# Eight-core adaLN block: a factored first stage, 64-row scores and values, and new instruction orders

## The chip, the cores and the metric

The kernel runs on all 8 cores of one Trainium2 chip (two dies of four cores). Two cores share one of the four batch entries; each computes three of its four tiles of 128 tokens, with its own copy of all weights and nothing exchanged. The metric is the device time in microseconds of the slowest core.

## What is computed

Cut to what matters, for each batch entry (512 tokens, width 128):

```python
mod = silu(c) @ wmod                     # sa, ca, ga, sb, cb, gb, each 128 wide
h = layernorm(x) * (1 + ca) + sa
x = x + ga * attn1(h)                    # random features: 16 heads of 8, 64 features each
h = layernorm(x) * (1 + cb) + sb
x = x + gb * six_layers(h)

def attn1(h):                            # q, k, v = h @ W.T + b
    logits = k @ W0 - 0.5 * sum(k * k)   # per head, 512 x 64
    alpha = softmax(logits over tokens and features)
    N, D = alpha.T @ v, sum(alpha over tokens)
    phi = softmax(q @ W0)
    return (phi @ N) / (phi @ D + 1e-6) @ Wo.T + bo

for each of six layers:                  # 16 heads of 64, window of 32 tokens
    q, k, v = shift(x) @ Wqkv;  q, k = rotary(l2norm(q)), rotary(l2norm(k))
    x = x + (softmax(mask(q @ k.T * 8)) @ v) @ Wo      # a window sees itself and the one before it
    x = x + (a * gelu(gate)) @ W2 + b2   # a, gate = layernorm(shift(x)) @ W1 + b1
```

All matmuls of values are float32: TensorE makes two passes of each, and a pass is one record of the profile. Transposes and the bfloat16 mask take one pass.

## The kernel before

The kernel has two blocks, one after the other: `attention1_block` (the first stage) and `layers_block`. In both, each engine has its own list of steps and works it off in order; semaphores tie the lists together. PSUM banks are handed out by two rings of four (`Ring`): `emptied` waits until a bank was read, `filled` until it was written, `free` until its former use was read.

**First stage.** One list, `FIRST`, serves all engines. The input is normalised (VectorE), turned (TensorE), scaled to hT (ScalarE), and projected to kT and qT. Key logits of tile t and head half c are one matmul on 64 rows (L516), copied by ScalarE (L278), with their maximum over features taken by VectorE (L358); query logits likewise (L524, L365, L370) and then exp and four transposes. After all keys the head maximum is taken over partitions (head_max, head_spread), subtracted from the key logits by VectorE and GpSimd (L395, L245), exp by ScalarE (L287). k_sum multiplies all 16 heads' weights with all values in 16 wide passes (L548), k_turn turns the result back (L559), k_norm sums D. q_num, q_back, ctx_turn and out give the output. Before any of this VectorE waits at L324 for the whole of the constants, to cast the identity and the mask, and only then copies the modulation (L332), which hT needs. SyncE issues the loads: x, the identity, `att` in two pieces (577 KB and 576 KB), the other constants (648 KB), the bias rows, then the weights of layers 0 and 1.

**Layers.** A unit m is tile t = m % 3 of layer l = m // 3. `TURN` holds one list for each engine; (kind, lag, i) in turn n means step `kind` of unit n - lag, part i. A unit passes through: x_turn (transpose, L1032; ScalarE writes xT); qk 0 to 3 and v 0, 1 (six products of 128x128 with 128x512, L1039, into PSUM); ScalarE squares qk (L828); VectorE rotates (L937, L940, two multiplications into u1 and u2) and sums squares (norm, L913), floor, root on ScalarE (Ln, Exp), newton (L923 to L930, rs); GpSimd adds (rope_add, L770) and multiplies by rs (scale, L775); rope turns q and k (L1048), ScalarE writes them to qBD (L857) and kT (L861). scores i covers windows 2i and 2i+1: a mask matmul (L1055) and 16 matmuls (L1060). qBD is block-diagonal: for each head pair and window the 64 rows of one head stand beside zeros, so that a matmul on 128 rows gives 64 output rows for two heads. Then max, shift (VectorE), exp (ScalarE), sum (VectorE), over (GpSimd), probs (transposes, L1070), copies to the block-diagonal pBD (L876, L877), values i (16 matmuls, L1085), oT (L883), out_w (L1096), x1w (L969), f_shift (L1104, L1107), f_stats (L974 to L981), GpSimd's f_root (L784), f_apply (L986, L987), f_turn (L1113), gate and value (L1120) with GELU, down (L1127).

The value rows take a way of their own. ScalarE copies v half p from PSUM to vb (L843). SyncE moves them to vp, in which each window stands below the one before it, so that 64 keys of a window lie on 64 partitions. That is one transfer of 32 rows by 2 KB for each window and each of its two places:

```python
for p in range(2):
    tr.emptied(sp, "v", m, p)
    ...
    for j in range(WPT):                       # 4 windows
        sp.dma_start(vp[64*p+WIN : 64*p+2*WIN, w0], src).then_inc(v_moved[t], 16)      # L737
        if w0 + 1 < NW:
            sp.dma_start(vp[64*p : 64*p+WIN, w0 + 1], src).then_inc(v_moved[t], 16)    # L739
```

There are `MOVES[t]` of them for a unit: 16, and 14 in the last tile of a layer. values waits until `v_moved[t]` has counted all of them, for both p. SyncE's list also issues the weight loads: load_small (rows, Wo, ffn; L607 to L609) once x of the layer before is made, and load_w (Wqkv, L601).

## Time and profile before

| | |
|---|---|
| runs shown | 457.33, 442.35, 445.39 us; median 445.39 |
| the profiled execution | 443.41 us, of which the slowest core's span (first to last instruction) is 441.5 us |
| spans of the 8 cores | 436.9 to 441.5 us, mean granted TensorE clock 0.944 to 0.960 |
| busy, share of the span | TensorE 86%, VectorE 71%, ScalarE 71%, GpSimd 54%, weight loads 59% |
| matmul passes | 3846 |
| transfers | 38.4 MB, 276 of them vb to vp |

Durations below come from the profiled execution, core 1. Times are us from the start of its span; "PEclk" is the granted share of 2.4 GHz. A group's mean duration includes the tail in which the next instruction has already begun, so a run of such instructions takes less than count times mean.

### The profile page before, as it was taken

The numbers are of one execution on the slowest core, as the hardware profiler recorded it, in microseconds if no ns is written. First come the engines' busy times: TensorE is split into PE (matmuls) and PEld (weight loads), VectorE is DVE, ScalarE is ACT, GpSimd is POOL, SyncE is SP. The second block draws the span as 40 slices with busy tenths as digits, with TensorE's granted clock in tenths as the row PEclk, the third lists the DMA queues.
The fourth block names the chain that finished last, engine by engine and source line by source line (L and its number), as shares of the span: only waits on it lengthen the run. The fifth ranks groups of instructions, "written<-read, shape, count | busy, mean of one in ns | idle before, by whom it ended". The sixth has DMA issues, their size and how long they took to land. (4 is left out here: it accounts for less than half of the span.)

```text
span 441.5 us, 10776 instructions; the slowest of 8 cores (436.9 to 441.5 us)
## 1 busy us (share of the span) xinstructions
PE 378.5 (86%) x3846; PEld 261.9 (59%) x3846; DVE 313.8 (71%) x693; ACT 311.8 (71%) x574; POOL 236.3 (54%) x187
## 2 busy tenths in 40 slices
PE   1694968589999998999999999999999999998764
PEld 1242433347676675767757677575767657676663
DVE  3188557676787878778787787878778787784512
ACT  1355214447989788797987989788897978986632
POOL 6103402755856577655766656675655846665020
...
DMA packets 18053, 38.37 MB, mean 87 GB/s; under 512 B 4944, under 2 KB 6352, under 8 KB 17232
## 3 DMA queue, kind: packets, MB, share of 16 engines
...
## 5 line engine op out<-in xcount | busy, mean ns | idle before, releaser
L770 POOL TENSOR_TENSOR ts<-u 128x1024 f32<-128x1024 f32 x36 | 84.9, 2360 | 65.9 <-DVE u L940 65.5
L1039 PE MATMUL pH<-w,xT 128*128 128x512 f32 x144 | 77.7, 629 | 2.6 <-ACT xT L821 2.6
L775 POOL TENSOR_TENSOR ts<-ts,rs 128x1024 f32<-128x1024 f32 x36 | 67.7, 1902 | 10.5 <-DVE rs L930 10.5
L937 DVE TENSOR_TENSOR u<-pH,tab 128x512 f32<-128x512 f32 x72 | 49.6, 689 | 29.3 <-ACT sq L828 28.8
L781 POOL TENSOR_TENSOR pr<-pr,den 128x512 f32<-128x512 f32 x36 | 36.8, 1042 | 48.8 <-DVE den L965 48.8
L828 ACT ACTIVATE sq<-pH 128x512 f32<-128x512 f32 x72 | 42.5, 593 | 9.8 <-PE pH L1039 9.4
L940 DVE TENSOR_TENSOR u<-pH,tab 128x512 f32<-128x512 f32 x72 | 48.9, 680 | 0.0
L1048 PE MATMUL pT<-consts,ts 128*128 128x128 f32 x288 | 42.9, 285 | 5.1 <-POOL ts L775 5.1
L811 ACT ACT_TABLE_LOAD x35 | 44.9, 1283 | 0.6
L1085 PEld LDWEIGHTS pT<-pBD,vp 128*64 128x64 f32 x1152 | 37.3, 145 | 13.1 <-ACT pBD L877 9.4
L857 ACT ACTIVATE qBD<-pT 64x512 f32<-64x512 f32 x72 | 42.7, 592 | 3.3 <-PE pT L1048 2.4
L913 DVE TENSOR_REDUCE ss<-sq 128x16 f32<-128x1024 f32 x36 | 43.5, 1208 | 0.0
L1060 PEld LDWEIGHTS pH<-kT,qBD 128*64 128x64 f32 x1152 | 36.5, 138 | 10.5 <-issue 10.5
L1060 PE MATMUL pH<-kT,qBD 128*64 128x64 f32 x1152 | 41.5, 225 | 0.0
L1085 PE MATMUL pT<-pBD,vp 128*64 128x64 f32 x1152 | 39.8, 231 | 0.3 <-ACT pBD L877 0.3
L1120 PE MATMUL pT<-xnT,ffn 128*128 128x128 f32 (+1 forms) x216 | 30.0, 291 | 9.9 <-ACT xnT L889 9.9
L1048 PEld LDWEIGHTS pT<-consts,ts 128*128 128x128 f32 x288 | 33.8, 149 | 7.3 <-POOL ts L775 6.2
L1039 PE MATMUL pT<-w,xT 128*128 128x512 f32 x72 | 35.9, 595 | 0.0
L1096 PE MATMUL pT<-wo,oT 128*128 128x128 f32 x288 | 35.2, 275 | 0.7 <-ACT oT L883 0.7
L1070 PEld LDWEIGHTS pT<-consts,pr 128*128 128x128 f32 x144 | 17.7, 149 | 28.3 <-POOL pr L781 23.7
L1096 PEld LDWEIGHTS pT<-wo,oT 128*128 128x128 f32 x288 | 33.6, 192 | 0.8 <-ACT oT L883 0.8
L1120 PEld LDWEIGHTS pT<-xnT,ffn 128*128 128x128 f32 (+1 forms) x216 | 25.9, 186 | 13.3 <-ACT xnT L889 13.3
...
## 6 DMA issues: line engine op xcount, KB each, us to landing
vp<-vb SPq DMA_DIRECT2D x276, 64.0 KB, 2.0
...
consts<-in_consts SPq DMA_DIRECT2D x1, 648.0 KB, 10.9
...
```

Source lines behind the costliest of these rows:

```text
L770: nc.gpsimd.tensor_tensor(ts[:, i], u1[:, i], u2[:, i], ALU.add).then_inc(added[i], 1)
L775: nc.gpsimd.tensor_tensor(part, part, bcast(rs[:, i * H:(i + 1) * H], DH), ALU.mult)\
L811: nc.scalar.preload_act_table_set(name)
L913: nc.vector.tensor_reduce(ss[:, i * H:(i + 1) * H], sq[:, i].rearrange("p (h d) -> p h d", d=DH), AX.X, ALU.add).then_inc(norm_done[i], 1)
L937: nc.vector.tensor_tensor(u1[:, j, cols].rearrange("p (h d) -> p h d", d=DH), bank[:].rearrange("p (h d) -> p h d", d=DH), over_heads(tab[ ...
L940: nc.vector.tensor_tensor(u2[:, j, cols].rearrange("p (h s d) -> p h s d", s=2, d=DH // 2), halves_swapped(bank[:]), tab[:, l % 2, 2 * j + ...
L1039: nc.tensor.matmul(ring.bank(kind, m, i)[:], xT[:, l % 2, t * P:(t + 1) * P], w[:, l % 2, c * HALF:(c + 1) * HALF], start=True, stop=True) ...
L1048: last = nc.tensor.transpose(tr.bank(kind, m, i)[:, k * P:(k + 1) * P], ts[:, j, g], ident)
L1060: last = nc.tensor.matmul(hold.bank(kind, m, i)[64 * (w2 % 2):64 * (w2 % 2) + 64, 64 * g:64 * (g + 1)], qBD[:, m % 2, g, w2].rearrange("p ...
L1085: last = nc.tensor.matmul(block_out[64 * c:64 * c + 64, w2], vp[:, t * WPT + 2 * i + w2, (2 * j + c) * DH:(2 * j + c + 1) * DH], pBD[:, i, ...
L1096: last = nc.tensor.matmul(tr.bank(kind, m, i)[:, 0:D], oT[:, m % 2, k], wo[:, l % 2, k], start=(k == 0), stop=(k == HP - 1))
L1120: last = nc.tensor.matmul(tr.bank(kind, m, i)[0:fn, k * P:(k + 1) * P], ffn[:, l % 2, first + f0:first + f0 + fn], xnT[:], start=True, sto ...
```

## The change

The first stage is rewritten: the modulation, the key and query weights and the features come in separate, smaller loads in the order of need; each engine has a list of its own; the feature matrix is packed so that both head halves share 512 columns; the key logits are shifted by their own row's maximum on GpSimd as they come, exp follows at once, and the difference to the head's maximum is applied as a factor on the values and on the ones beside them (`weigh`); the sums over tokens are then made head pair by head pair (n_sum, 32 matmuls with 18 columns), and so is the context (q_ctx). The casts that wait for the constants move behind `rows`.

In the layers, qBD and pBD are gone: qT and pT are plain, and scores and values use matmuls on 64 rows. scores is one step for both halves and values too. root, floor and newton are made for q and k apart, and scale in four halves. ScalarE issues the weight loads in place of SyncE. All lists are new.

```diff
@@ first stage: lists
+FIRST = {
+    "tensor": [("mod", 0), ("h_turn", 0), ("proj_k", 0), ("k_logits", 0), ("k_logits", 1), ("proj_q", 0), ("k_logits", 2),
+               ("k_logits", 3), ("key_norm", 0), ("k_logits", 4), ("k_logits", 5), ("k_logits", 6), ("k_logits", 7),
+               ("q_logits", 0), ("q_logits", 1), ("proj_v", 0), ("q_logits", 2), ("q_logits", 3),
+               ("head_max", 0), ("q_turn", 0), ("q_turn", 1), ("q_logits", 4), ("q_logits", 5), ("q_turn", 2),
+               ("q_turn", 3), ("head_spread", 0), ("q_turn", 4), ("q_turn", 5), ("rows", 0), ("n_sum", 0), ("k_norm", 0),
+               ("q_ctx", 0), ("q_ctx", 1), ("ctx_turn", 0), ("q_ctx", 2), ("out", 0), ("ctx_turn", 1), ("out", 1),
+               ("ctx_turn", 2), ("out", 2)],
+    "scalar": [("h_turn", 0), ("proj_k", 0), ("key_norm", 0), ("k_logits", 0), ("k_logits", 1), ("proj_q", 0),
+               ("k_logits", 2), ("k_logits", 3), ("k_logits", 4), ("k_logits", 5), ("k_logits", 6), ("k_logits", 7),
+               ("k_exp", 0), ("k_exp", 1), ("q_exp", 0), ("q_exp", 1), ("k_exp", 2), ("q_turn", 0), ("q_turn", 1),
+               ("q_exp", 2), ("q_exp", 3), ("k_exp", 3), ("q_turn", 2), ("q_turn", 3), ("weigh", 0), ("q_exp", 4),
+               ("q_exp", 5), ("q_turn", 4), ("q_turn", 5), ("ctx_turn", 0), ("ctx_turn", 1), ("ctx_turn", 2)],
+    "vector": [("k_logits", i) for i in range(8)] + [
+               ("q_logits", 0), ("q_logits", 1), ("key_norm", 0), ("q_logits", 2), ("head_max", 0), ("q_logits", 3),
+               ("proj_v", 0), ("head_spread", 0), ("q_logits", 4), ("q_logits", 5), ("weigh", 0), ("rows", 0),
+               ("n_sum", 0), ("k_norm", 0), ("q_ctx", 0), ("q_ctx", 1), ("out", 0), ("q_ctx", 2), ("out", 1), ("out", 2)],
+}
...
@@ first stage: loads
             sp.dma_start(x0[:], a["x"]).then_inc(in_x, 16)
+            sp.dma_start(att[:, :A_BK], a["att"][:, :A_BK]).then_inc(in_m, 16)
             sp.dma_start(consts[:, :C_SHIFT], a["consts"][:, :C_SHIFT]).then_inc(in_id, 16)
-            sp.dma_start(att[:, :A_RF], a["att"][:, :A_RF]).then_inc(in_w, 16)
-            sp.dma_start(att[:, A_RF:], a["att"][:, A_RF:]).then_inc(in_rf, 16)
-            sp.dma_start(consts[:, C_SHIFT:], a["consts"][:, C_SHIFT:]).then_inc(in_c, 16)
+            sp.dma_start(att[:, A_BK:A_RF], a["att"][:, A_BK:A_RF]).then_inc(in_w, 16)
+            sp.dma_start(att[:, A_RF:A_REST], a["att"][:, A_RF:A_REST]).then_inc(in_rf, 16)
+            sp.dma_start(consts[:, C_SHIFT:C_ROT], a["consts"][:, C_SHIFT:C_ROT]).then_inc(in_c, 16)
             sp.dma_start(brow[:], a["brow"].partition_broadcast(P)).then_inc(in_b, 16)
+            sp.dma_start(att[:, A_REST:], a["att"][:, A_REST:]).then_inc(in_rest, 16)
+            sp.dma_start(consts[:, C_ROT:], a["consts"][:, C_ROT:]).then_inc(in_rot, 16)
+            load_small(sp, a, big, sems, 0)
             load_qkv(sp, a, big, sems, 0)
-            load_small(sp, a, big, sems, 0)
             load_qkv(sp, a, big, sems, 1)
...
@@ first stage: GpSimd, shift of the key logits
+                pool.wait_ge(mk_done, 2 * t + 2)
+                part = lg[:, t].rearrange("p (h f) -> p h f", f=NF)
+                nc.gpsimd.tensor_tensor(part, part, bcast(mk[:, t], NF), ALU.subtract).then_inc(k_shifted, 1)
...
@@ first stage: VectorE, factor on the values
+                elif kind == "weigh":
+                    dve.wait_ge(w_ready, 1)
+                    tr.emptied(dve, "proj_v", 0)
+                    nc.vector.tensor_tensor(vext[:], vext[:], comb[:].rearrange("p t (g k) -> p (t g) k", k=2).unsqueeze(3)
+                                            .broadcast_to([P, NT * HP, 2, DH1 + 1]), ALU.mult).then_inc(vw_ready, 1)
...
@@ first stage: TensorE
+                elif kind == "n_sum":
+
+                    pe.wait_ge(e_ready, NT)
+                    pe.wait_ge(vw_ready, 1)
                     tr.free(pe, kind, i)
+                    x = 2 * (DH1 + 1)
                     for g in range(HP):
-                        k, own = g % 4, slice(VCOLS * (g % 4), VCOLS * (g % 4 + 1))
-                        last = nc.tensor.matmul(tr.bank(kind, i)[:, VCOLS * g:VCOLS * (g + 1)],
-                                                ns[:, g // 4, k * P:(k + 1) * P], ident[:, own], start=True, stop=True)
+                        for t in range(NT):
+                            last = nc.tensor.matmul(tr.bank(kind, i)[:, x * g:x * (g + 1)], lg[:, t, g * P:(g + 1) * P],
+                                                    vext[:, t * HP + g].rearrange("p k x -> p (k x)"),
+                                                    start=(t == 0), stop=(t == NT - 1))
...
@@ layers: lists (the new ones)
 TURN = {
     "tensor": [
+        ("rope", 2, 1), ("f_shift", 3, 0), ("scores", 2, 0), ("f_turn", 3, 0), ("v", 2, 0), ("qk", 1, 0),
+        ("gate", 3, 0), ("value", 3, 0), ("qk", 1, 1), ("v", 1, 1), ("probs", 2, 1), ("probs", 2, 0),
+        ("down", 3, 0), ("rope", 1, 2), ("x_turn", 0, 0), ("values", 2, 0), ("rope", 1, 3), ("qk", 0, 3),
+        ("qk", 0, 2), ("out_w", 2, 0), ("rope", 1, 0),
     ],
     "scalar": [
+        ("f_turn", 3, 0), ("v", 2, 0), ("exp", 2, 1), ("exp", 2, 0), ("gate", 3, 0), ("qk", 1, 0),
+        ("qk", 1, 1), ("v", 1, 1), ("probs", 2, 1), ("probs", 2, 0), ("load_small", 0, 0), ("rope", 1, 2),
+        ("x_turn", 0, 0), ("root", 1, 0), ("values", 2, 0), ("values", 2, 1), ("qk", 0, 3), ("load_w", 3, 0),
+        ("rope", 1, 3), ("qk", 0, 2), ("rope", 1, 0), ("rope", 1, 1), ("root", 0, 1),
     ],
     "vector": [
+        ("floor", 1, 0), ("newton", 1, 0), ("rotate", 0, 3), ("norm", 0, 1), ("out_w", 2, 0),
+        ("f_stats", 2, 0), ("rotate", 0, 2), ("f_apply", 2, 0), ("floor", 0, 1), ("max", 1, 1), ("max", 1, 0),
+        ("shift", 1, 1), ("shift", 1, 0), ("sum", 1, 1), ("sum", 1, 0), ("newton", 0, 1), ("value", 2, 0),
+        ("rotate", 0, 0), ("down", 2, 0), ("rotate", 0, 1), ("norm", 0, 0),
     ],
     "gpsimd": [
+        ("f_root", 2, 0), ("rope_add", 0, 1), ("over", 1, 1), ("over", 1, 0), ("scale", 0, 2),
+        ("scale", 0, 3), ("rope_add", 0, 0), ("scale", 0, 0), ("scale", 0, 1), ("tables", -1, 0),
+        ("x1b", 1, 0),
     ],
     "sync": [
...
@@ layers: GpSimd
                 elif kind == "scale":
-                    rs_ready.wait(pool, m)
-                    added.wait(pool, m, i)
-                    part = ts[:, i].rearrange("p (h d) -> p h d", d=DH)
-                    nc.gpsimd.tensor_tensor(part, part, bcast(rs[:, i * H:(i + 1) * H], DH), ALU.mult)\
+                    j, hh = divmod(i, 2)
+                    rs_ready.wait(pool, m, j)
+                    added.wait(pool, m, j)
+                    part = ts[:, j, hh * HALF:(hh + 1) * HALF].rearrange("p (h d) -> p h d", d=DH)
+                    nc.gpsimd.tensor_tensor(part, part, bcast(rs[:, i * 8:(i + 1) * 8], DH), ALU.mult)\
                         .then_inc(scaled[i], 1)
...
@@ layers: ScalarE
-                    if j == 0:
-
-                        src = bank.rearrange("p (k w q) -> p k w q", k=4, q=WIN)
-                        for c in range(2):
-                            ins = nc.scalar.activation(qBD[64 * c:64 * c + 64, m % 2, 4 * hh:4 * hh + 4, :, c, :],
-                                                       src[64 * c:64 * c + 64], ACT.Copy)
-                        ins.then_inc(tr.read(kind, m, i), 1)
-                    else:
-                        nc.scalar.activation(kT[:, 4 * hh:4 * hh + 4, WIN + t * P:WIN + (t + 1) * P],
-                                             bank.rearrange("p (k c) -> p k c", c=P), ACT.Copy)\
-                            .then_inc(tr.read(kind, m, i), 1)
+                    dst = (qT[:, m % 2, 4 * hh:4 * hh + 4] if j == 0 else
+                           kT[:, 4 * hh:4 * hh + 4, WIN + t * P:WIN + (t + 1) * P])
+                    nc.scalar.activation(dst, bank.rearrange("p (k c) -> p k c", c=P), ACT.Copy)\
+                        .then_inc(tr.read(kind, m, i), 1)
...
-                    src = tr.bank(kind, m, i)[:].rearrange("p (k c q) -> p k c q", c=2, q=WIN)
-                    dst = pBD[:, i].rearrange("p (k c) h q -> p k (c h) q", c=2)
-                    nc.scalar.activation(dst[0:64, :, 0::3], src[0:64], ACT.Copy)
-                    ins = nc.scalar.activation(dst[64:P, :, 1:3], src[64:P, :, ::-1], ACT.Copy)
-                    ins.then_inc(tr.read(kind, m, i), 1)
+                        tr.filled(act, "values", m - 1, 1)
+                    nc.scalar.activation(pT[:, i].rearrange("p j c -> p (j c)"), tr.bank(kind, m, i)[:], ACT.Copy)\
+                        .then_inc(tr.read(kind, m, i), 1)
...
+                elif kind == "load_small":
+
+                    if t == OWN - 1 and l + 1 < DEPTH:
+                        x_made(act, l * OWN - 1)
+
+                        for name in ("ld_rows", "ld_wo", "ld_ffn"):
+                            act.wait_ge(sems[name], 16 * (l + 1))
+                        load_small(act, a, big, sems, l + 1)
+                elif kind == "load_w":
+
+                    if t == OWN - 1 and l + 2 < DEPTH:
+                        for c in range(4):
+                            hold.filled(act, "qk", m, c)
+                        for c in range(2):
+                            tr.filled(act, "v", m, c)
+                        load_qkv(act, a, big, sems, l + 2)
...
@@ layers: TensorE, scores
-                    for j in range(4):
-                        tr.emptied(pe, "rope", m, j)
-                    hold.free(pe, kind, m, i)
-                    nc.tensor.matmul(hold.bank(kind, m, i)[:].rearrange("p (h c) -> p h c", c=2 * WIN), identb[:],
-                                     over_heads(mask[:, int(t > 0 or i > 0)], HP), start=True, stop=True)
+                    for c in range(2):
+                        hold.free(pe, kind, m, c)
+                        nc.tensor.matmul(hold.bank(kind, m, c)[:].rearrange("p (h c) -> p h c", c=2 * WIN), identb[:],
+                                         over_heads(mask[:, int(t > 0)], HP), start=True, stop=True)
                     for g in range(HP):
-                        for w2 in (2 * i, 2 * i + 1):
+                        if g % 4 == 0:
+                            tr.emptied(pe, "rope", m, g // 4)
+                            tr.emptied(pe, "rope", m, 2 + g // 4)
+                        for w2 in range(WPT):
                             k0 = t * P + w2 * WIN
-                            last = nc.tensor.matmul(hold.bank(kind, m, i)[64 * (w2 % 2):64 * (w2 % 2) + 64,
-                                                                          64 * g:64 * (g + 1)],
-                                                    qBD[:, m % 2, g, w2].rearrange("p c q -> p (c q)"),
-                                                    kT[:, g, k0:k0 + 2 * WIN], start=False, stop=True,
-                                                    skip_group_check=True)
-                    last.then_inc(hold.full, 1)
+                            for c in range(2):
+                                own = slice(64 * c, 64 * c + 64)
+                                last = nc.tensor.matmul(hold.bank(kind, m, c)[WIN * w2:WIN * (w2 + 1), 64 * g:64 * (g + 1)],
+                                                        qT[own, m % 2, g, WIN * w2:WIN * (w2 + 1)],
+                                                        kT[own, g, k0:k0 + 2 * WIN], start=False, stop=True,
+                                                        skip_group_check=True)
+                                if g == HP - 1 and w2 == WPT - 1:
+                                    last.then_inc(hold.full, 1)
...
@@ layers: TensorE, values
+                    for c in range(2):
+                        tr.emptied(pe, "probs", m, c)
                     pe.wait_ge(v_moved[t], 16 * MOVES[t] * (l + 1))
                     if t > 0:
                         pe.wait_ge(v_moved[t - 1], 16 * MOVES[t - 1] * (l + 1))
-                    tr.free(pe, kind, m, i)
+                    for p in range(2):
+                        tr.free(pe, kind, m, p)
                     for j in range(H // 4):
-                        block_out = tr.bank(kind, m, i)[:, j * P:(j + 1) * P].rearrange("p (c w q) -> p w c q", c=2, w=2)
-                        for w2 in range(2):
+                        for w2 in range(WPT):
                             for c in range(2):
-                                last = nc.tensor.matmul(block_out[64 * c:64 * c + 64, w2],
-                                                        vp[:, t * WPT + 2 * i + w2, (2 * j + c) * DH:(2 * j + c + 1) * DH],
-                                                        pBD[:, i, 4 * j + 2 * w2 + c].rearrange("p c q -> p (c q)"),
-                                                        start=True, stop=True)
-                    last.then_inc(tr.full, 1)
+                                for p in range(2):
+                                    own, q0 = slice(64 * p, 64 * p + 64), WIN * w2
+                                    last = nc.tensor.matmul(tr.bank(kind, m, p)[64 * c:64 * c + 64, j * P + q0:j * P + q0 + WIN],
+                                                            vp[own, t * WPT + w2, (2 * j + c) * DH:(2 * j + c + 1) * DH],
+                                                            pT[own, c, j, q0:q0 + WIN], start=True, stop=True)
+                                    if j == H // 4 - 1 and w2 == WPT - 1 and c == 1:
+                                        last.then_inc(tr.full, 1)
```

## Rows read from the trace of the kernel before

**Rows 1.** Middle, by windows: length, busy of PE, PEld, DVE, ACT, POOL, clock, DMA

```profile
200.00:300.00 100.00, 94.74 (x1079) 67.57 (x1078) 79.70 (x177) 84.02 (x156) 64.73 (x52) 1.00 0.41 113
```

**Rows 2.** Two lines of TensorE: durations, first and last start

```profile
L1032 PE MATMUL pT<-consts,xr x15: 272/272/272, 114.7 to 380.4; 128*128 128x128 f32 x15
...
L1055 PE MATMUL pH<-mask,identb x36: 376/379/477, 88.4 to 415.6; 128*128 128x512 bf16 x36
```

**Rows 3.** SyncE's queue in time, unit 11: start, us, what

```profile
286.57 0.51 SPq L737 DMA_DIRECT2D vp<-vb  x1
...
295.10 0.57 SPq L737 DMA_DIRECT2D vp<-vb  x1
```

**Rows 4.** Lines of the transfers, a load's issue, the copy of v

```profile
L737 SPq DMA_DIRECT2D vp<-vb x144: 507/575/1540, 75.7 to 408.4; - x144
DMA to landing us min/median/max: 1.9/2.0/3.6
...
L607 SPq DMA_DIRECT2D rows<-in_rows x6: 565/566/736, 4.6 to 334.7; - x6
...
L843 ACT ACTIVATE vb<-pT x36: 589/595/599, 75.1 to 400.1; 128x512 f32<-128x512 f32 x36
```

**Rows 5.** TensorE in time, one turn: start, us, line, tiles, passes

```profile
233.32 2.08 PE L1085 MATMUL pT<-pBD,vp 128*64 128x64 f32 x64
...
236.26 1.95 PE L1096 MATMUL pT<-wo,oT 128*128 128x128 f32 x16
...
238.59 0.43 PE L1104 MATMUL pT<-x1w,consts 128*128 128x64 f32 x2
...
240.84 1.15 PE L1060 MATMUL pH<-kT,qBD 128*64 128x64 f32 x32
...
246.72 1.02 PE L1039 MATMUL pT<-w,xT 128*128 128x512 f32 x2
247.59 0.27 PE L1032 MATMUL pT<-consts,xr 128*128 128x128 f32 x1
```

**Rows 6.** VectorE in time, end of f_apply

```profile
240.84 0.34 DVE L987 TENSOR_SCALAR xn<-pT,mv,frs 128x64 f32<-128x64 f32 x1
```

**Rows 7.** Groups by line and shape: busy us, mean ns | idle before

```profile
L937 DVE TENSOR_TENSOR u<-pH,tab 128x512 f32<-128x512 f32 x72 | 49.6, 689 | 29.3 <-ACT sq L828 28.8
...
L857 ACT ACTIVATE qBD<-pT 64x512 f32<-64x512 f32 x72 | 42.7, 592 | 3.3 <-PE pT L1048 2.4
```

**Rows 8.** A pause of TensorE and what follows, cores 1 and 4

```profile
78.00:83.00 5.00, 0.00 (x0) 0.00 (x0) 4.27 (x9) 1.92 (x5) 3.68 (x3) 0.87 0.43 107
83.00:88.60 5.60, 5.56 (x19) 3.77 (x19) 2.72 (x4) 3.45 (x6) 4.20 (x2) 0.50 0.28 70
...
core 4: us, PE busy (x) PEld busy (x) DVE busy (x) ACT busy (x) POOL busy (x), PEclk, DMA share, GB/s
...
83.00:88.60 5.60, 4.99 (x29) 3.67 (x31) 2.99 (x5) 4.04 (x7) 4.45 (x3) 0.70 0.36 88
```

**Rows 9.** Matmuls on row halves, weight loads on column quarters, in time

```profile
22.30 1.13 PE L516 MATMUL pK<-att,kT 64*128 64x512 f32 x4
...
57.13 0.13 PEld L574 LDWEIGHTS pU<-phiT,nxt 128*32 128x32 f32 x4 [0.19 <-issue]
```

**Rows 10.** First stage and the last unit, in time

```profile
13.55 0.23 DVE L325 CAST identb<-consts 128x128 bf16<-128x128 f32 x1 [3.22 <-DMA consts<-in_consts]
...
21.18 1.28 DVE L358 TENSOR_REDUCE mk<-lg 128x8 f32<-128x512 f32 x2 [7.00 <-ACT lg L278]
...
53.06 1.86 PEld L559 LDWEIGHTS pU<-consts,ns 128*128 128x128 f32 x16 [1.63 <-ACT ns L290]
...
61.65 0.29 DVE L446 TENSOR_TENSOR cx<-pU,rd 128x128 f32<-128x128 f32 x1
...
67.09 0.47 PE L1032 MATMUL pT<-consts,xr 128*128 128x128 f32 x1 [3.46 <-DVE xr L1018]
...
427.80 2.05 PE L1096 MATMUL pT<-wo,oT 128*128 128x128 f32 x16 [0.70 <-ACT oT L883]
```

427 lines of the change are left out of this document (172 added, 255 removed).

## The prediction

> **What bounds the kernel now.** I read the windows first, then one turn of TensorE in the timeline, then SyncE's queue, then the edges. In the middle of the run TensorE is busy 94.7 of 100 us at the full clock, ScalarE 84.0, VectorE 79.7, GpSimd 64.7 [rows 1]. The layers are 18 units (6 layers, 3 tiles), and each engine repeats a written list once per unit, a "turn". The transpose of the layer input (L1032) starts at 114.7 us for unit 3 and at 380.4 for unit 17 [rows 2]: 14 turns in 265.7 us, 18.98 each. So the span of 441.5 is 67.1 (first transpose, the first stage is over) + 47.6 (units 0 to 3) + 14 x 18.98 + 61.1 (unit 17 to the end). TensorE's list is fixed, so a matmul that waits holds up every one behind it; now none waits long.
>
> **Where the change puts the tightest wait.** The value rows of a unit go from PSUM through a ScalarE copy (L843) and then through 16 small transfers (14 in the last tile of a layer) that SyncE issues one by one, and the values matmuls wait for all of them. In a unit with 14 the first is issued at 286.57 and the last at 295.10 [rows 3], and one lands 2.0 us after its issue [rows 4]. An issue takes 0.575 us, and the next follows 0.62 after its start: 16 take 15 x 0.62 + 2.0 = 11.3 us, 14 take 10.1. Some issues take up to 1.5 us [rows 4] (the unit above: 10.5 in place of 10.1). The mean over the tiles is 10.9; I add 0.7 for slow issues and 0.3 for weight loads that run beside them: 11.9 us. Now v is computed more than a turn ahead of its values, and these 12 us cost nothing.
>
> In the new list v(m,0) is at lag 2, and so is values(m), 11 places behind it in the same turn. The loop of the transfers is unchanged: it waits for half 0 before it issues anything, and half 1 comes behind. That v(m,1) is there a turn earlier helps nothing. So in every turn:
> - v(m,0) to its copy: 1.0 us for two passes of 512 columns [rows 5], 0.6 for the copy [rows 4], 0.1 between: 1.7.
> - Transfers: 11.9. Values start 13.6 us after v(m,0).
> - TensorE's own work in between is three products of 512 columns at 0.87 [rows 5], gate and value 1.4, probs, down, a rope and x_turn 2.2: 6.2 us. Beside it runs the softmax of the scores just ahead of v: two maxima, two shifts and a sum on VectorE, each of the size of a rotate half (0.69, [rows 7]), then GpSimd; behind it VectorE's newton, value, rotate and down stand before x_turn. I get x_turn about 8 us behind v(m,0), and TensorE then stands still for 5.6.
> - From values to the next v(m+1,0), all in TensorE's list: values 2.0 [rows 5], a rope 0.5, two qk 1.75, out_w 1.8 [rows 5], two ropes 0.9, so f_shift starts after 7.0. From the start of f_shift to the end of f_apply is 2.6 us now, 238.59 to 241.18 [rows 5, 6]. In the new list a rotate (two of 0.69, 1.25 as they overlap [rows 7]) stands between f_stats and f_apply, of which 0.6 lies beside GpSimd's root: 3.25. Then f_turn, 0.1. Sum 10.35. The new scores, 2.1 with f_shift, are covered by that.
> - The clock. TensorE stood still from 78.0 to 83.0 us, and over the next 5.6 us its granted clock was 0.50, 1.2 of 2.4 GHz, with 5.56 us busy; on another core it was 0.70, which is 3.4 us at 0.50 [rows 8]. Half clock costs half of such a time where TensorE sets the pace, as it does in the 7.0 us from values on. I take 3.4 us a turn: 1.7. Ends: nothing, and 2.8.
>
> Turn: 1.7 + 11.9 + 10.35 + 1.7 = 25.65 us against 18.98. The dependence closes through TensorE's list, so no slack later on gives it back.
>
> **Scores and values on 64 rows.** Now a unit has 32 scores and 32 values matmuls, two passes each, on 128 rows by 64 columns: 32 passes take 1.15 us, 64 take 2.08 [rows 5], near 29 ns a pass after the tail, two tiles at once. Afterwards it has 64 of each on 64 rows. No row shows 64 rows by 32 or 64 columns with four or eight tiles at once. Near it come the logits, on two halves of the rows: 4 passes of 512 columns in 1.13 us [rows 9], where two passes one after another take 1.02 [rows 5]; and four loads of 32 columns within 0.13 us [rows 9], so column quarters run together as well. I take both at once. A tile now starts a pass every 58 ns. Scores: 128 passes on 8 tiles, 16 x 58 = 0.95 us in place of 1.9. Values: 128 on 4 tiles, 32 x 58 = 1.9, as now. Ends: 0.95 and 1.0 at the low one; at the high one each pass at today's 29 ns, 3.7 for each part. What scores gain is lost in the wait anyway. By the Trainium skill ("TensorE: Matmul & The Clock Gate", section "Wait — 56ns, not 53.3ns?") two matmuls never start closer than about 25 ns; each part would then cost 3.2 us, an estimate from the page. The four loads within 0.13 us speak against it as a limit over several tiles.
>
> **Beside the path.** ScalarE's two split copies become whole ones: of four qBD copies of 0.59 a unit [rows 7] two are left, and likewise of pBD, 2.4 us saved; root in halves adds 0.5. It issues the loads in one turn of three, at most 0.57 each as on SyncE [rows 4], 2.3 us; behind them in its list stand rope(1,2) and x_turn, and for these TensorE waits, in the turn's empty 5.6 us. VectorE gains one more floor and newton, 1.2 us, GpSimd four half scales for two whole ones, 0.2. All this is covered by a turn of 25.65; in one of 18 it would not be, since ScalarE and VectorE would carry some 16 us each.
>
> **First stage.** Gone are VectorE's wait for all constants, 3.2 us idle up to 13.55 [rows 10], before it copies the modulation, a first load of 577 KB in one piece, the long sums, k_turn and q_back. The first key maximum is at 21.2 [rows 10]; I take 14. Then VectorE sets the pace: 8 maxima 5.1, 6 query pairs 7.9, key norm, head maximum and their waits 2.2, bias 0.8, spread and weighing 1.0: 31. The small sums are 64 passes with 128 columns of weights; 16 such loads take 1.86 us [rows 10], so 7.4: 38.4. Copies and norm 1.5, context products 48 passes, 5.6: 45.5. From the last context product to x_turn(0) is 61.65 to 67.09, 5.4 [rows 10]. So x_turn(0) at 51 in place of 67.1, 16 us less. Ends 47, and 56 with the half clock in the sums.
>
> **Sum.** 51. Then 20 to v(0,0): now the first mask of scores starts at 88.4 [rows 2], 21.3 behind x_turn(0); ends 18 and 24. Then 17 turns of 25.65, 436. Behind v(17,0): 1.7 + 10.5 (14 transfers) + values 2.0, copies 1.3, clock 1.3, and from out_w to the end 13.7 as now, 427.80 to 441.5 [rows 10]: 30.5. Span 537.5. The profiled execution took 443.41 at a span of 441.5, so 539.4; the median of the runs shown, 445.39, is 2.0 above the profiled one: **541 us**.
>
> **Rivals.**
> (a) The 64-row tiles overlap no further than two at a time: values +1.8, scores 3.7 in place of 0.95, of which the f chain covers 1.15, so +1.6. Turn 29.1, 17 turns +59: **600**. For it: no row has such small passes in such numbers. Against it: the two overlaps of [rows 9].
> (b) Faster: the transfers don't gate. Place: SyncE's queue between v(m,0) and values(m). TensorE needs 8 us there by itself; 1.7 + 15 issues + 2.0 fit into that once an issue falls below 0.29 us, now that ScalarE issues the loads. Then VectorE with its two roots sets a turn of about 18.2: 51 + 47 + 14 x 18.2 + 60 + 3.9 = **417**. Against it: 0.507 is the shortest of 144 issues [rows 4], also in units with no load near.
> (c) In between: issues of 0.4 us and no loss of clock. Turn 1.7 + 8.5 + 10.35 = 20.6, **455**. No row speaks for it.
> (d) The transfers gate as forecast, but the clock stays full: turn 23.95, **512**. Against it: the trace has no pause of 5 us without a drop.
>
> **Chances.** The forecast, with (d) at its lower side, 0.78 (its own range 500 to 575); (a) 0.11; (b) 0.06; (c) 0.05. At the low end: transfers 10.9, no loss of clock, a turn of 22.9, and the low ends of the edges, 490. At the high end (a), 600. A measurement of this kernel tells about 2% from no change. Faster by over 2%: 0.07, (b) and a little of (c); within 2%: 0.03, from (c); slower: 0.90.
>
> **What would show it.** Right: x_turn starts 25 to 26 us apart; the first values pass of a unit is released by the last landing on vp, with TensorE idle 5 to 6 us ahead of it; granted clock near 0.9 in the middle, no other engine over 70% busy; first x_turn at 51. Wrong in one step: scores wider than 1.5 us says (a); issues on vp under 0.5 us say (b) or (c); turns of 24 at clock 1.00 say (d). If x_turn starts are under 20 us apart, the argument on the transfers has failed as a whole.

## The result and the profile after

The kernel after takes **626.66 us** (median of 4 runs, 623.68 to 627.51) against 445.58 before (442.35 to 457.33): ratio 1.4106, 95% interval 1.3988 to 1.4225. I had forecast 541 us, range 490 to 600. The direction was right, the number wrong, and the time lies outside the range. In some executions the cores of one die show a lower granted clock and take longer (459.39 us of the kernel before, two cores at 0.89); the ratios here, and the times and ratios of the variants below, are of the executions without that.

Page of the profiled execution: the span, the busy time of each engine and TensorE's in 40 slices.

```profile
span 621.9 us, 15614 instructions; the slowest of 8 cores (611.7 to 621.9 us)
PE 443.4 (71%) x6210; PEld 325.2 (52%) x6210; DVE 373.7 (60%) x760; ACT 263.6 (42%) x535; POOL 238.0 (38%) x223
PE   5889763869793869794867857686838687775855
```

No engine is the bound any more (71, 60, 42, 38%). The middle by windows, core 4, against [rows 1]:

```profile
100.00:200.00 100.00, 66.87 (x1038) 49.48 (x1041) 61.98 (x119) 42.40 (x90) 45.30 (x43) 0.71 0.25 63
200.00:300.00 100.00, 77.79 (x1142) 57.59 (x1136) 60.83 (x118) 44.99 (x91) 38.10 (x35) 0.72 0.25 72
```

TensorE is busy 66.9 and 77.8 us of 100 at a mean granted clock of 0.71 and 0.72, where it was 94.74 at 1.00. The transposes of the layer input (L997 now, against [rows 2]) start 29.2 us apart on average from unit 3 (132.9) to unit 17 (541.9):

```profile
L997 PE MATMUL pT<-consts,xr x18: 272/328/473, 71.5 to 541.9; 128*128 128x128 f32 x18
```

**One turn.** TensorE in time around unit 7, the lines that answer to [rows 5]:

```profile
312.12 0.33 PE L997 MATMUL pT<-consts,xr 128*128 128x128 f32 x1
317.99 3.64 PE L1056 MATMUL pT<-pT,vp 64*64 64x32 f32 x128 [5.54 <-DMA vp<-vb]
324.83 1.95 PE L1067 MATMUL pT<-wo,oT 128*128 128x128 f32 x16
328.49 1.51 PE L1029 MATMUL pH<-kT,qT 64*32 64x64 f32 x128
330.76 1.03 PE L1004 MATMUL pT<-w,xT 128*128 128x512 f32 x2
```

The mechanism of the forecast is there: TensorE stands still for 5.54 us ahead of values (L1056), released by a transfer onto vp. In all 18 units of this core values start 0.20 us behind the last landing, and TensorE's idle time ahead of them is 5.9 us on average, 3.2 to 5.5 without weight loads beside the transfers and 8.9 to 10.6 with them. SyncE's queue, first and last of the 16 issues of this unit, against [rows 3]:

```profile
305.48 0.51 SPq L706 DMA_DIRECT2D vp<-vb  x1
...
315.76 0.59 SPq L708 DMA_DIRECT2D vp<-vb  x1
```

The first goes out as the copy of v ends (305.46), values start 2.2 us after the last issue began. And the scores are cheap: 128 passes in 1.51 us at clock 1.00, 12 ns each, if wider than the 0.95 us I had.

**What I hadn't seen.** The same turn on VectorE, GpSimd and ScalarE, around v(8,0), whose matmuls end at 331.8:

```profile
330.46 2.07 DVE L883 TENSOR_SCALAR sf<-ss 128x16 f32<-128x16 f32 x1
```

```profile
330.15 2.35 POOL L728 TENSOR_TENSOR ts<-u 128x1024 f32<-128x1024 f32 x1 [0.70 <-DVE u L905]
```

```profile
332.57 0.22 ACT L794 ACTIVATE ln<-sf 128x16 f32<-128x16 f32 x1 [4.23 <-DVE sf L883]
332.94 0.44 ACT L837 ACTIVATE xnT<-pT,ffn 128x128 f32<-128x128 f32 x1
333.28 0.59 ACT L803 ACTIVATE vb<-pT 128x512 f32<-128x512 f32 x1
```

VectorE's floor, a max over 128x16 numbers, takes 2.07 us and ends at 332.53, just behind GpSimd's rope_add (330.15 + 2.35 = 332.50). ScalarE's root waits for it, and in ScalarE's list f_turn and the copy of v stand behind root. So the copy ends at 333.87, 2.1 us after v's matmuls. In the whole run:

```profile
L883 DVE TENSOR_SCALAR sf<-ss x36: 164/1348/2072, 79.3 to 572.1; 128x16 f32<-128x16 f32 x36
```

164 ns when free, 1348 in the median; 34 of the 36 end 0.03 or 0.04 us behind the end of a rope_add. Three of the longest waits of the run, core 4 (us in total, times, longest; for values the profile names the landing in 10 of the 18 units):

```profile
ACT oT L831 <- PE pT L1056: 107.7, 18, 10.3
ACT ln L794 <- DVE sf L883: 88.7, 32, 4.3
PE pT L1056 <- DMA vp<-vb: 43.9, 10, 5.5
```

**First stage.** TensorE in time, against [rows 10]:

```profile
38.45 13.68 PE L525 MATMUL pU<-vext,lg 128*128 128x18 f32 x64
54.16 7.01 PE L544 MATMUL pU<-nxt,phiT 128*128 128x18 f32 x32 [0.45 <-DVE nxt L417]
61.26 3.44 PE L544 MATMUL pU<-nxt,phiT 128*128 128x18 f32 x16
71.45 0.47 PE L997 MATMUL pT<-consts,xr 128*128 128x128 f32 x1 [2.51 <-DVE xr L983]
```

The first transpose comes at 71.45; I had said 51, and before it was 67.09. The sums take 13.7 us where I had 7.4, the context products 10.45 where I had 5.6. And the sums begin at 38.45 where I had 31. VectorE ends the weighing at 35.78: it had waited 2.7 us for key logits and then 2.66 for head_spread (L515), whose matmuls stood behind others in TensorE's list. Ahead of n_sum in that list stands `rows` (L461):

```profile
32.25 0.22 DVE L398 TENSOR_TENSOR comb<-mks,pU 128x64 f32<-128x64 f32 x1 [2.66 <-PE pU L515]
35.03 0.75 DVE L403 TENSOR_TENSOR vext<-vext,comb 128x576 f32<-128x576 f32 x1
36.74 1.91 PE L461 MATMUL pU<-att,csilu 128*128 128x512 f32 x2
```

By windows:

```profile
25.00:30.00 5.00, 3.56 (x15) 1.73 (x16) 4.34 (x11) 4.23 (x7) 2.12 (x4) 0.68 0.13 54
...
35.00:45.00 10.00, 9.79 (x41) 8.36 (x40) 4.02 (x12) 1.71 (x3) 0.00 (x0) 0.50 0.01 2
...
55.00:65.00 10.00, 10.00 (x48) 10.00 (x49) 1.09 (x4) 0.28 (x1) 0.00 (x0) 0.50 0.00 0
```

The granted clock falls before 30 us, where TensorE is busy 3.56 of 5 us, and then stays at 0.50 (1.2 GHz) from 30 to 65, though TensorE is busy 9.8 and 10.0 of 10 us. All eight cores have it at 0.50 in the context products, seven of them in all the sums.

### The profile page after: what moved, and what is told of

The parts are those of the page before. It is cut to its first block and busy times, and to the rows that moved or that the text cites. A ratio compares the mean times of both kernels' runs of the same rounds, so it can differ in the third digit from the quotient of the medians.

```text
span 621.9 us, 15614 instructions; the slowest of 8 cores (611.7 to 621.9 us)
## 1 busy us (share of the span) xinstructions
PE 443.4 (71%) x6210; PEld 325.2 (52%) x6210; DVE 373.7 (60%) x760; ACT 263.6 (42%) x535; POOL 238.0 (38%) x223
## 5 line engine op out<-in xcount | busy, mean ns | idle before, releaser
L1056 PE MATMUL pT<-pT,vp 64*64 64x32 f32 x2304 | 66.2, 292 | 106.5 <-issue 62.6
L1056 PEld LDWEIGHTS pT<-pT,vp 64*64 64x64 f32 x2304 | 64.1, 221 | 109.9 <-issue 109.9
L728 POOL TENSOR_TENSOR ts<-u 128x1024 f32<-128x1024 f32 x36 | 84.4, 2344 | 47.1 <-issue 25.6
L1004 PE MATMUL pH<-w,xT 128*128 128x512 f32 x144 | 88.7, 730 | 0.6 <-ACT xT L780 0.6
L734 POOL TENSOR_TENSOR ts<-ts,rs 128x512 f32<-128x512 f32 x72 | 73.5, 1042 | 29.4 <-DVE rs L895 29.4
L748 POOL TENSOR_TENSOR x1b<-x1w,rows 128x128 f32<-128x128 f32 x18 | 8.2, 455 | 154.7 <-DVE x1w L934 154.7
L831 ACT ACTIVATE oT<-pT 128x512 f32<-128x512 f32 x36 | 19.5, 595 | 107.7 <-PE pT L1056 107.7
L883 DVE TENSOR_SCALAR sf<-ss 128x16 f32<-128x16 f32 x36 | 57.6, 1601 | 0.6
L1013 PE MATMUL pT<-consts,ts 128*128 128x128 f32 x288 | 51.3, 320 | 5.8 <-POOL ts L734 5.8
L1004 PEld LDWEIGHTS pH<-w,xT 128*128 128x128 f32 x144 | 32.7, 251 | 27.5 <-issue 25.7
L794 ACT ACTIVATE ln<-sf 128x16 f32<-128x16 f32 x36 | 7.8, 216 | 88.7 <-DVE sf L883 88.7
L1091 PEld LDWEIGHTS pT<-xnT,ffn 128*128 128x128 f32 (+1 forms) x216 | 29.1, 203 | 21.9 <-ACT xnT L837 19.0
```

Source lines behind the costliest of these rows:

```text
L728: nc.gpsimd.tensor_tensor(ts[:, i], u1[:, i], u2[:, i], ALU.add).then_inc(added[i], 1)
L734: nc.gpsimd.tensor_tensor(part, part, bcast(rs[:, i * 8:(i + 1) * 8], DH), ALU.mult)\
L883: nc.vector.tensor_scalar(sf[:, heads], ss[:, heads], NORM_FLOOR2, None, ALU.max).then_inc(floored[i], 1)
L1004: nc.tensor.matmul(ring.bank(kind, m, i)[:], xT[:, l % 2, t * P:(t + 1) * P], w[:, l % 2, c * HALF:(c + 1) * HALF], start=True, stop=True) ...
L1013: last = nc.tensor.transpose(tr.bank(kind, m, i)[:, k * P:(k + 1) * P], ts[:, j, g], ident)
L1056: last = nc.tensor.matmul(tr.bank(kind, m, p)[64 * c:64 * c + 64, j * P + q0:j * P + q0 + WIN], vp[own, t * WPT + w2, (2 * j + c) * DH:(2 ...
```

## The experiments

Theory T: a turn is v(m,0), its copy, 16 transfers issued one by one, values, and the way to the next v. Rival N: the new orders are slow by themselves. Where times of two variants are compared below, both were measured beside the kernel before (medians 443.7 to 445.4).

### Taking the transfers out of the turn

**v_early**

```
 tensor: - ("f_turn",3,0), ("v",2,0), ("qk",1,0)      + ("f_turn",3,0), ("qk",1,0)
         - ("qk",1,1), ("v",1,1)                      + ("qk",1,1), ("v",1,0), ("v",1,1)
 scalar: the same
```

> Edit: v(m,0) goes from lag 2 to lag 1, beside v(m,1), in TensorE's and in ScalarE's list; nothing else. Theory T (the turn of the kernel after is set by v(m,0), its copy, 16 transfers issued one by one and then values, all inside one turn): the transfers now have a whole turn, so the first values pass of a unit no longer waits for a landing, the turn falls from 29.1 us to about 20 (what TensorE's own work, the f chain and the half clock leave), and the whole from 627 to 440-490 us. Rival N (the new orders are slow by themselves: floor, root and the f chain hold each other up through the fixed lists, and the transfers only fill a gap that is there anyway): the turn stays above 25 us, the whole above 550.

Measured: 518.66 us (516.82 and 520.5), 108 less. No values step waits for a landing any more; an ordinary turn takes 21.9 us, the average is 23.5. T holds for its mechanism; the price is between the two theories' numbers: with the transfers out of the way the orders are still 3 us a turn slower than before. What stands there now, core 4:

```profile
ACT ln L794 <- DVE sf L883: 92.6, 32, 4.6
```

**half1_first**

```
-                    for p in range(2):
+                    for p in (1, 0):
                         tr.emptied(sp, "v", m, p)
```

> Edit: the loop over the two halves of a unit's transfers runs over half 1 first, whose values are in SBUF a turn earlier, then half 0. Theory T: only 8 of the 16 issues (7 of 14) stand behind the copy of v(m,0), 8 x 0.62 = 5.0 us less between that copy and values; 17 turns x 5.0 = 85 us, so about 542 us. If something else then ends last (TensorE's own work up to values, 8 us by my prediction), less: down to 3 us a turn, 575. Rival N: under 1 us a turn, 610 or more.

Measured: 512.88 us (510.93 to 514.42), 114 less, where T had 85. A one-line change of the order of SyncE's issues gives back two thirds of the loss. It gives more than its eight issues. I put the rest down to the clock, which is higher when the pauses are gone: 100 us of the middle, core 4, against 0.72 above:

```profile
200.00:300.00 100.00, 83.64 (x1350) 58.87 (x1351) 81.45 (x155) 56.26 (x118) 51.76 (x45) 0.86 0.27 71
```

Values take 2.07 us again in it (3.64 after a pause, at half clock), 1.6 us a turn.

**loads_tiny**

```
+    full = slice(None) if l < 2 else slice(0, 8)
-    sp.dma_start(big["w"][:, l % 2], a["Wqkv"][l])
+    sp.dma_start(big["w"][:, l % 2, full], a["Wqkv"][l][:, full])      (rows, wo, ffn alike)
```

> Edit: from layer 2 on the weight loads fetch 8 columns in place of all of them, same queue, places and semaphores; the layers from 2 on thus compute with old weights, and the time is read for the transfers alone. Theory C (every third turn takes 32 to 35 us in place of 27 to 28.5 because the small transfers land behind the weight loads that ScalarE issues at the same time, 15.7 to 17.6 us from first issue to last landing in place of 10.1 to 12.6): all turns now 27 to 28.5, 5 turns x 5 us less, about 602 us. Rival (the third turn is long since ScalarE waits or spends its time in issuing): under 8 us less.

Measured: 601.92 us (598.8 to 606.68), 25 less. Theory C holds: in the kernel after a turn with loads takes 32.0 to 35.5 us and the others 26.8 to 29.1; in this one all from unit 3 on take 26.3 to 28.5. (Part of it are TensorE's pauses inside scores and values, of which more below: 8.5 us a core in the kernel after, 3.4 here.) In the trace after, unit 9's last transfer is issued at 370.46 and its last landing is at 376.8, 6.3 us in place of 2.0, with ScalarE's three loads issued at 367.7 to 368.7.

### The floor and GpSimd

**floor_stt**

```
- tensor_scalar(sf, ss, NORM_FLOOR2, None, max)
+ scalar_tensor_tensor(sf, ss, NORM_FLOOR2, ss, max, max)
```

> Edit: VectorE's floor (max of 128x16 sums with a constant, 36 times, mean 1.60 us in the trace) is written as scalar_tensor_tensor with the sums as both operands, the same values. Theory P (the single-source form waits for the end of the tensor_tensor that GpSimd has running; the two-source form doesn't, as newton's first step, of the same size, takes 0.34): floor falls to 0.2-0.4 us, ScalarE's wait ahead of ln goes down from 88.7 us to under 50, v(m,0) is copied 1.5-2.3 us earlier in each turn, the whole 25 to 39 us less: 588 to 602 us. Rival (the time of floor is the wait for its own sum, or lies beside something later): floor gets short, and the whole moves by under 6 us. Third: both forms wait for GpSimd, and nothing changes.

Measured: 626.7 us (625.14 to 627.88). Nothing changed, and the floor neither:

```profile
L883 DVE SCALAR_TENSOR_TENSOR sf<-ss x36: 165/1351/2072, 79.8 to 568.1; 128x16 f32<-128x16 f32 x36
```

So P fell in this form, and the third possibility came true: both forms stand back for GpSimd.

**floor_reduce**

```
+ ss = sb("ss", [P, 2 * H, 2])        filled with NORM_FLOOR2 once; norm writes ss[..., 0]
- tensor_scalar(sf, ss, NORM_FLOOR2, None, max)
+ tensor_reduce(sf, ss, AX.X, max)
```

> Edit: norm writes its 16 sums beside a column that holds the floor, and floor is a tensor_reduce (max over the two) in place of tensor_scalar, the same values. In the run with scalar_tensor_tensor the floor still ended with GpSimd's rope_add (2.07 us at 330.5, GpSimd from 330.15 to 332.5), while norm, a tensor_reduce from SBUF, ran beside it in its usual 1.2. Theory P2 (elementwise operations of VectorE on SBUF alone stand back for GpSimd's, reductions don't): floor falls to 0.2-0.3 us, ScalarE's wait ahead of ln falls from 89 to under 50 us, v(m,0) is copied up to 2 us earlier in each turn, the whole 20 to 39 us less, 588 to 607. Rival: floor still ends with rope_add, no change. Second rival: floor gets short but v's copy doesn't come earlier, since the maxima or f_turn end as late: under 6 us.

Measured: 606.62 us (606.3 to 611.56), 20 less (18 by the ratios, 1.3697 to 1.4106), at the edge of the range of P2. The line of the floor and ScalarE's wait for it:

```profile
L885 DVE TENSOR_REDUCE sf<-ss x36: 173/182/188, 80.0 to 549.0; 128x16 f32<-128x32 f32 x36
```

```profile
ACT ln L796 <- DVE sf L885: 41.8, 21, 2.6
```

182 ns in place of 1348, at every of 36 times, with GpSimd working beside it. From the start of v(m,0) to the end of its copy a turn now takes 1.8 us, in the kernel after 2.8. The form decides: tensor_scalar and scalar_tensor_tensor wait for the end of GpSimd's running tensor_tensor, tensor_reduce doesn't. Newton's first two steps, of two inputs in SBUF and the same size, do it too in the kernel after: 0.43 and 0.97 us at the median with GpSimd beside them, 0.17 without. The Trainium skill ("SBUF — State Buffer", section "SBUF: two separate sides") has this: VectorE and GpSimd share one port pair by an exclusive lock, held for the whole instruction, and it is needed by an operation of VectorE in a two-port mode or with two SBUF inputs. By the Trainium skill's page "VectorE: DVE Perf Modes" (section "The perf-mode tier table") tensor_scalar in fp32 from SBUF runs in a doubled mode and tensor_reduce never does. The trace agrees with both in all three forms.

**v_early_floor** has both edits.

> Edit: v_early and floor_reduce together. In v_early an ordinary turn takes 21.93 us and ScalarE still waits 92 us for floor. Theory P2: without that wait the ordinary turn falls by 1 to 2.3 us, the whole from 521 to 482-504. Rival: another chain of the same length stands beside it, and the whole stays over 512. For a version faster than the kernel before (445) a turn of 17.5 us were needed; no theory gives that.

Measured: 492.17 us, from one execution and so without an interval, 26 less than v_early and inside P2's range. The trace is of another execution (500.02 us); on its core 4 (clock 0.90, v_early 0.88) ordinary turns take 18.9 to 20.0 us against 21.9, and the average from unit 3 on is 21.05 against 23.54, still over the 18.98 of before.

### Splitting the change: stage, 64 rows, orders

**new_stage**

```
 kernel before, with attention1_block, its orders and its inputs of the kernel after
```

> Edit: the kernel before with the first stage of the kernel after and nothing else of it (its layers, orders and 128-row scores and values as before). The trace of the kernel after has its first x_turn at 71.5 us, that of before at 67.1. If the stage is what its trace shows, x_turn(0) at 71 and the whole 4 us longer, 448 us. Rival, my prediction's term (51 us): what made it 71 there is the state of the clock or the rest of the change, and the whole becomes 430.

Measured: 452.92 us (449.45 to 453.52), ratio 1.0185 (1.0133 to 1.0237), 8 us longer. It is the first theory, not my term: x_turn(0) comes at 73.83 on core 4. Of the 8 some 2.4 belong to the experiment: n_sum starts at 40.8 on core 4, in the kernel after at 38.45; I put it down to the two zeroed block tiles that GpSimd must still fill for the old layers, which wasn't tried.

**warm_stage**

```
 q_turn 4 and 5, ahead of wait_ge(phi_ready):  + 4 and 1 x matmul(bank, ident, hT)
 head_max, ahead of wait_ge(mkt_ready):        + 3 x matmul(bank, ident, hT)
```

> Edit: the kernel after with eight products of 512 columns more on TensorE in the first stage, into banks that are overwritten by the next step: three ahead of head_max's wait, four and one ahead of the waits of the last two q_turns, where TensorE stands still for 2.3 us each. Theory W (the half clock from 26.8 to 78 us comes from these pauses, and the sums and context products are then slow because they begin at half clock): the granted clock stays 1.00 into n_sum, the 64 passes of n_sum take 7 to 8 us in place of 13.7 and the 48 of q_ctx 5.6 in place of 10.5, x_turn(0) comes at 60, the whole about 11 us less, 615. Rival S (the passes of 18 columns don't hold the clock up, whatever comes before them): full clock up to n_sum, half again inside it, x_turn(0) at 66 or later, the whole within 5 us.

Measured: 624.89 us (621.14 to 626.27), within 2 us. TensorE by windows, core 4, and n_sum in time:

```profile
35.00:40.00 5.00, 5.00 (x34) 3.80 (x32) 2.21 (x6) 1.48 (x3) 0.00 (x0) 1.00 0.01 3
40.00:45.00 5.00, 5.00 (x32) 5.00 (x32) 1.33 (x6) 0.00 (x0) 0.00 (x0) 0.66 0.01 2
45.00:50.00 5.00, 3.99 (x18) 3.78 (x18) 0.80 (x4) 0.00 (x0) 0.00 (x0) 0.50 0.00 0
```

```profile
37.78 10.18 PE L531 MATMUL pU<-vext,lg 128*128 128x18 f32 x64
```

The clock is full up to n_sum and falls inside it, on this core with TensorE busy 5.00 of 5 us, and it does so on all eight. The numbers are Rival S's: x_turn(0) at 67.29, the context products as slow as before. But the pauses ahead have a share in it: the sums take 10.18 us in place of 13.68, over half of what the half clock had cost them.

**fill_stage**

```
 new_stage + warm_stage's products;  n_sum: if g % 2 == 1, q_ctx: if g % 4 == 3:
+    nc.tensor.matmul(lr.bank("q_logits", 0)[:], ident, hT[:], start=True, stop=True)
```

> Edit: new_stage with the eight wide products of warm_stage and, besides, one product of 512 columns ahead of every second head group in n_sum (four) and one in every four products of q_ctx, into a bank that nothing reads any more. In warm_stage the granted clock fell from 1.00 to 0.50 inside n_sum, with TensorE busy 5.00 of 5 us. Theory S (the narrow passes are what lets the clock fall): with wide products between them it stays 1.00 to the end of q_ctx; n_sum 7.4 and four products of 0.87 = 10.9 us, q_ctx 5.6 and six of 0.87 in all = 11; x_turn(0) 7 us earlier than in new_stage (75.6 on the same core), the whole 444 to 449 in place of 453. Rival (the clock falls for the time since the start, or for load on the die, whatever the passes are): half clock at the same place as in warm_stage, and the wide products cost 1.7 us each: x_turn(0) later than 75.

Measured: 460.96 us (458.28 and 463.64), 8 more than new_stage, ratio 1.0363 (1.0231 to 1.0496) against 1.0185. Core 0 by windows:

```profile
45.00:50.00 5.00, 5.00 (x35) 4.04 (x34) 0.00 (x0) 0.00 (x0) 0.00 (x0) 1.00 0.00 0
50.00:55.00 5.00, 3.99 (x20) 2.94 (x20) 0.80 (x4) 0.00 (x0) 0.00 (x0) 0.78 0.01 3
55.00:60.00 5.00, 5.00 (x15) 3.45 (x16) 0.55 (x2) 0.00 (x0) 0.00 (x0) 0.50 0.00 0
```

With wide products between, the clock outlives n_sum on core 0 and four others (16 narrow passes in 1.85 us, 116 ns each, as I had predicted for full clock), which it did on none in warm_stage; then two waits of 0.5 us come, and it falls and stays down, wide products or not. On cores 2, 4 and 6 it falls inside n_sum already. x_turn(0) comes at 78.29 on core 0, 73.91 in new_stage. So narrow passes are a part of the cause, not all of it; what exactly holds the clock stays open, and the remedy costs more than it gives.

**old_orders**

```
 kernel after; TURN of the kernel before in all lists, the halves of root, floor, newton, scale side by side,
 scores and values one step each at the place of their first; loads on SyncE
```

> Edit: the kernel after with the orders of the kernel before in all five lists (root, floor, newton and scale in halves next to each other, scores and values as the one step that they are now, the weight loads on SyncE); first stage and 64-row scores and values stay. Theory O (the orders alone carry the loss, because v(m,0) and values share a turn): v is again more than a turn ahead, the 12 us of transfers are covered, a turn is 18 to 19.5 us, the whole 435 to 460. Rival Q (the doubled matmuls of scores and values carry a good part, by TensorE's instructions arriving late in the middle of them, 20 us in v_early, and by the dips of the clock): turn 21 or more, the whole over 480.

Measured: 508.62 us (506.95 to 511.28), ratio 1.1463 (1.1399 to 1.1526), which is 510 beside a kernel before of 445. Rival Q. The orders (with the place of the loads) carry 117 us of the loss, but 57 remain over new_stage (ratio 1.0185), which I had priced at nothing.

**values64**

```
 new_stage; - 2 steps of 32 products, 128 rows, 64 columns (pBD)
            + 1 step of 128 products, 64 rows, 32 columns, alternating between the banks p = 0, 1 (pT)
```

> Edit: the kernel new_stage with values alone on 64 rows (128 products of 32 columns in one step in place of 64 of 64 columns in two, whole copies of the probabilities on ScalarE); scores, all other steps and all orders stay as in the kernel before. In old_orders the 64-row scores and values, with root in halves and the scores as one step, cost 57 us over new_stage (510 to 453): 1.5 us in an ordinary turn and 4 to 6 in every third. Theory I (TensorE's instructions arrive late in the middle of long series of small products while weights are loaded, and each doubled series brings such pauses): values alone give pauses in every third turn of 1 to 3 us, the ordinary turn stays 18.7, the whole 458 to 470. Rival J (the price is the order: all scores in one step start the whole softmax late and no longer cover the f chain): values alone cost nothing, 453 or, as ScalarE has 1.2 us less to do, less.

Measured: 470.9 us (467.17 to 473.36), 18 more than new_stage. Both theories miss: there are hardly any pauses (one, of at most 0.84 us, on six of the eight cores), and it isn't free. TensorE in time, values and what follows, of new_stage and of values64, core 4:

```profile
200.98 2.08 PE L1050 MATMUL pT<-pBD,vp 128*64 128x64 f32 x64
203.00 1.09 PE L1013 MATMUL pT<-consts,ts 128*128 128x128 f32 x8
203.93 1.95 PE L1061 MATMUL pT<-wo,oT 128*128 128x128 f32 x16
```

```profile
204.57 2.07 PE L1053 MATMUL pT<-pT,vp 64*64 64x32 f32 x128
206.57 1.09 PE L1012 MATMUL pT<-consts,ts 128*128 128x128 f32 x8
208.45 2.02 PE L1064 MATMUL pT<-wo,oT 128*128 128x128 f32 x16 [0.79 <-ACT oT L847]
```

The passes cost the same 2.07 us. But the two banks now fill in turns and end together, so both of ScalarE's copies begin at the end of values, and out_w waits 0.79 us for the second. A turn is 0.85 us longer on average (19.05 to 19.90).

**old_tiny** is old_orders with the edit of loads_tiny.

> Edit: the kernel old_orders with weight loads of 8 columns from layer 2 on (old weights from there on, the time is read for the transfers). Theory I: the pauses inside scores and values (15 us a core) and the long third turns (24 to 26 us) go, turns are 20.3 throughout, the whole 25 to 32 us less, 480 to 485. Rival J (the third turn is long by its orders, waits for weights or tables): pauses stay or go, but the whole stays over 497.

Measured: 499.95 us (499.35 to 500.66), ratio 1.1248 (1.1134 to 1.1362), 10 less: not theory I's number, and over the 497 that J named. The third turns fall from 25.6 to 26.0 us to 21.9 to 23.6. The pauses (gaps over 0.5 us between passes of one step) fall from 15.4 us a core (mean of eight) to 12.5, not to none, the longest from 5.0 to 2.7: loads lengthen them and don't make them.

**split_far**, **split_near**

```
 old_orders;  far:  scores g 0-3, f_turn, gate, scores g 4-7, value      near: scores g 0-3, f_turn, scores g 4-7, gate
```

> Edit: old_orders with the scores in two parts in TensorE's list, head groups 0 to 3, then f_turn and gate of the unit before, then groups 4 to 7 (the masks, banks and signals as before). Theory I (an instruction packet that TensorE has not got in time, as its scores pass 256 instructions in 1.5 us): with 2.3 us of large products in the middle of them the packets keep up, the pauses inside scores and values fall from 15 us a core to under 6, in the third turns above all, the whole from 510 to about 500; against that the softmax starts 1.3 us later, which may cost up to that much a turn, 22 us. Rival K (the packets come late because the DMA engines are full, however TensorE's list is spaced): the pauses stay within 12 to 18 us, the same places in time of the loads.

> Edit: as split_far, but the second part of the scores stands between f_turn and gate. The two parts are then 0.3 us apart: by both theories the pauses stay, 12 to 18 us a core. Theory L (part of the 1.6 us that a turn of old_orders has over new_stage is the f chain, which the scores no longer cover: TensorE waits 0.55 us ahead of gate and 1.55 ahead of down): 0.55 of it goes, 17 x 0.55 = 9 us, the whole about 501. Rival: the softmax, 0.3 us later, gives it back, 510.

Measured, split_far: 530.41 us (530.35 to 533.51), ratio 1.1977 (1.1807 to 1.2146). The pauses fall from 15.4 to 8.4 us a core, more than K allows, less than I promises, and every turn gets 2.1 us longer (20.3 to 22.4), more than the 1.3 I had for the later softmax; that it is the softmax was not tried. split_near: 502.96 us (499.51 to 505.8), ratio 1.132 (1.1159 to 1.1481) against 1.1463: the direction of L, not settled at that size, and the pauses stay, 15.2 us a core. TensorE's waits, first of old_orders and then of new_stage, core 4:

```profile
PE pT L1109 <- DVE uT L971: 23.8, 18, 1.6
PE pT L1078 <- ACT oT L842: 13.3, 17, 1.2
PE pH L1040 <- issue: 12.5, 5, 3.1
```

```profile
PE pT L1092 <- DVE uT L960: 5.3, 18, 1.0
```

By these waits that is the price of the 64-row part with the old orders: 18.5 us ahead of down, which the scores no longer cover, 13 for the late copies of values, 12.5 of pauses inside scores; the other 13 of the 57 lie in the third turns and the clock, and are not taken apart.

## Why the prediction was wrong

- **What bounds the kernel, and where the new wait is**: right. The order of the queue, the release by the last landing and TensorE's idle time (5 to 6 us forecast, 5.9 on average, though of two groups, 3.2 to 5.5 and 8.9 to 10.6, so that the average fits in part by luck) are as forecast, and moving v or half of the issues out takes 108 and 114 us away. Of the 85.7 us that the forecast fell short 20 lie in the first stage, 58 in the 17 turns and 4 in the tail.
- **First stage, 51 us**: three terms failed. "VectorE sets the pace: 31" left out what VectorE waits for and what stands ahead of n_sum in TensorE's list; the sums began at 38.45, the largest miss, 7.4 us. The sums and the context products, 7.4 and 5.6 us, were taken at full clock and took 13.7 and 10.45; the price of a narrow pass itself, 116 ns at full clock, was right (fill_stage). My high end, 56, had the half clock in the sums alone. The first key maximum at 14 was right (14.55).
- **The turn, 25.65 us**: it is 29.08 from copy to copy of v (94.72 to 589.08 in 17 turns), 3.4 more. Its terms: the transfers 12.7 on average in place of 11.9, where loads run beside them 15.7 to 17.6 and not 0.3 more; loads_tiny gives 25 us in all. Landing to values 0.2, which I had left out. From the start of values to the next v 13.3 in place of 12.05 (10.35 + 1.7), most of it the clock (below). Here the step "v(m,0) to its copy, 1.7" failed: it took 2.8 on average and 3.1 in unit 8, since root stands ahead of it in ScalarE's list and waits for a blocked floor. With the floor as a reduction it is 1.8. I had written that the added floor and newton of 1.2 us were covered in a turn of 25.65. Newton was; floor took 1.35 us at the median for 0.16, and it was on the path.
- **The clock in the turn**: 1.7 us taken, and values alone lost 1.6 (3.64 to 2.07), rope and qk behind it 1.2 more (2.53 us for four passes that take 1.88 at 1.00): 2.8 in all, my high end. The mark "near 0.9 in the middle" was missed, it was 0.71 and 0.72.
- **Scores and values on 64 rows**: scores 1.51 us for 0.95, values 2.07 at full clock for 1.9; the scores stayed off the path, as said. By the Trainium skill's page "TensorE: Matmul & The Clock Gate" (section "Wait — 56ns, not 53.3ns?") two starts never come closer than 25 ns, which would make 3.2 us for 128, an estimate from the page. Measured are 12 ns a pass over several tiles at once, and the measurement decides. What I had not priced is what goes with them: banks that end together, and pauses. In the kernel after the pauses stand in the scores, just ahead of v, or in v itself, and are in part on the path: from values to v's copy it took 17.4 and 18.0 us in units 4 and 13, 16.1 on average.
- **Tail**: 32.8 us from the copy of v(17,0) in place of 28.8; not taken apart.
- **Rivals**: both marks of (a) were met, scores over 1.5 us by 0.01 and values of 3.7 by 3.64; but values take 2.07 at full clock (half1_first, values64), so its cause, tiles that don't overlap, is out, and my marks had left out the clock. (b), (c) and (d) are out: no issue on vp took under 0.5 us, and the clock was not full. None of them was the blocked floor. That (a)'s 600 comes nearest to 627 is luck.
- **Range**: its high end took the worst of one unknown. The first stage, the transfers beside loads, the clock and the copy of v all erred upward together, since in a chain in which everything waits each delay adds.

The ladder: before 445, new first stage +8 (453), values on 64 rows +18 (471), scores on 64 rows in one step with root and scale in halves +39 (510), orders and loads on ScalarE +117 (627). The steps are by the ratios. None of the four pays for itself, and no version here beats the kernel before; root and scale in halves and the place of the loads were not tried alone.
